# Graph attention in fp32 on one core: sums folded on VectorE, and one projection by row groups for each unit

### Which function is being tuned?

```python
# x: (8, 1024, 64), adj: (1024, 1024) of zeros and ones
def gat_layer(x, graph, W, b):
    h = x @ W
    s = jnp.einsum('bnd,bmd->bnm', h, h) * graph
    s = jnp.where(s == 0.0, NEG_INF, s)
    a = jax.nn.softmax(s, axis=2)
    return jnp.einsum('bnm,bmd->bnd', a, h) + b
heads = jax.vmap(lambda W, b: gat_layer(flow_x, graph, W, b))(Wh, bh)
cat = jnp.moveaxis(heads, 0, 2).reshape(B, N, H * D)
x = jax.nn.leaky_relu(cat, negative_slope=0.01)
out = gat_layer(x, graph, W_out, b_out)
return jax.nn.leaky_relu(out, negative_slope=0.01)
```

### What was edited?

Sums of `cc` 0: ScalarE copies the lower half, and VectorE adds it to the upper half in PSUM, 256 queries into each half of the partitions. Sums of `cc` 1: each half of the partitions holds 256 queries, summed over all eight tiles, and ScalarE copies 256 columns. The inverses are written in the same order, spread by four transposes for both `cc`, and applied by one multiplication. Two matmuls, one on each half of the rows, project into banks 6 and 7, and one ScalarE instruction takes both. Both matmuls for the next y, the copies of its upper part by ScalarE and the subtractions by VectorE move to tiles 0 to 3, and the turning back for the output layer is spread over eight units. In the last unit the leaky step is made by VectorE.

```diff
 # ScalarE
+                act.wait_ge(s("pv"), 8 * v + 4 * cc + 12)
+                if cc == 0:
+                    act.activation(low_sum[F:P, :], ps[F:P, 6, :], ACT.Copy).then_inc(s("osum"), 1)
+                else:
+                    act.wait_ge(s("normed"), v + 1)
+                    act.activation(osum[:, QUART:HALF], ps[:, 6, 0:QUART], ACT.Copy).then_inc(s("osum"), 1)
-                act.activation(osum[:, cc, :], ps[:, 6, :], ACT.Copy).then_inc(s("osum"), 1)
...
-                    act.activation(zc[:, cc, :], ps[:, 7, :], ACT.Identity, ...)
+                    act.activation(zc[:].rearrange("p c (g n) -> p g c n", g=2), ps[:, 6:8, :].rearrange("p g (c n) -> p g c n", c=2), ACT.Identity, ...)
...
+                    if t == 1 and not last:
+                        take_y(v + 1, 0)
+                    if t == 3 and not last:
+                        take_y(v + 1, 1)
+                    if t == 4 and not first:
+                        take_sum(v - 1, 1)
+                    if t == 6 and not first:
+                        take_proj(v - 1, prev_out)
                     if t < 7:
                         exp(v, t + 1)
                     elif not last:
                         exp(v + 1, 0)
+                    if t == 0 and not first:
+                        take_sum(v - 1, 0)
 # TensorE
-                    for i in range(2):
-                        last = nc.tensor.matmul(ps[i * F:i * F + F, 6, :], xs[:, 2 * part + i, :], pt[:, 2 * part + i, :], start=(part == 0), stop=(part == 3), skip_group_check=True)
+                    for m in (2 * part, 2 * part + 1):
+                        for g in range(2):
+                            last = nc.tensor.matmul(ps[g * F:g * F + F, 6, 0:QUART], xs[:, m, :], pt[:, m, g * QUART:g * QUART + QUART], start=(m == 0), stop=(m == T - 1), skip_group_check=True)
...
-                    last = nc.tensor.transpose(ps[:, 7, i * P:i * P + P], rinv[:, 4 * cc + i:4 * cc + i + 1].to_broadcast([P, P]), ident[:])
+                    last = nc.tensor.transpose(ps[:, 7, i * P:i * P + P], rinv[:, i * P:i * P + P], ident[:])
...
-                nc.tensor.matmul(ps[:, 7, :], (fold if out_unit else w2)[:], onorm[:], start=True, stop=True).then_inc(s("projected"), 1)
+                for g in range(2):
+                    rows = slice(g * F, g * F + F)
+                    last = nc.tensor.matmul(ps[:, 6 + g, :], (fold if out_unit else w2)[rows, :], onorm[rows, :], start=True, stop=True)
+                last.then_inc(s("projected"), 1)
...
-                    if t >= 6:
-                        weigh(v, 0, t - 6, o)
+                    if t == 7:
+                        weigh(v, 0, 0, o)
+                        weigh(v, 0, 1, o)
...
+                    if t == 0 and not last:
+                        pe.wait_ge(s("y_out"), 2 * v + 2)
+                        if not first:
+                            pe.wait_ge(s("z"), v)
+                        make_y(v + 1, 0, next_out)
+                    if t == 2 and not last:
+                        pe.wait_ge(s("y_out"), 2 * v + 3)
+                        make_y(v + 1, 1, next_out)
+                    if t == 4 and not first:
+                        repeat_inverse(v - 1)
                     if t == 5 and not first:
+                        project(v - 1, prev_out)
 # VectorE
+                where = rinv[:].rearrange("p (c i g f) -> p c g i f", c=2, g=2, f=F)[:, cc]
+                total = sums[:, 4 * cc:4 * cc + 4].rearrange("p (g i) -> p g i", g=2)
+                nc.vector.reciprocal(where, total.unsqueeze(3).to_broadcast([P, 2, 2, F])).then_inc(s("rinv"), 1)
+            def fold_sum(v):
+                dve.wait_ge(s("osum"), 3 * v + 2)
+                dve.wait_ge(s("normed"), v + 1)
+                for g in range(2):
+                    cols = slice(g * QUART, g * QUART + QUART)
+                    last = nc.vector.tensor_tensor(osum[g * F:g * F + F, 0:QUART], ps[0:F, 6, cols], low_sum[F:P, cols], ALU.add)
+                last.then_inc(s("osum"), 1)
...
+                    if t == 0 and not first:
+                        fold_sum(v - 1)
+                    if t == 1 and not last:
+                        take_y(v + 1, 0)
+                    if t == 2 and not first:
+                        invert(v - 1, 1)
+                    if t == 3 and not last:
+                        take_y(v + 1, 1)
                     if t >= BY_DMA:
                         copy(v, t)
+                    if t == 4 and not first:
+                        normalise(v - 1)
 # GpSimd: both halves of the leaky step follow sum_parts(v, b); they stood before and after it
```

More of the change, by code:

```diff
@@ L41 @@
 HALF = 512
+QUART = 256
 WCOL = 2 * P + 2
@@ L171, in residual_graph_layers @@
         sums = sb("sums", [P, T])
-        rinv = sb("rinv", [P, T])
+        rinv = sb("rinv", [P, HALF])
         cur_scale = sb("cur_scale", [P, 1])
-        osum = sb("osum", [P, 2, HALF])
+        osum = sb("osum", [P, HALF])
         onorm = sb("onorm", [P, HALF])
+        low_sum = sb("low_sum", [P, HALF])
         w2 = sb("w2", [P, P])
         zc = sb("zc", [P, 2, HALF])
-        zm = sb("zm", [P, 2, HALF])
+        zm = sb("zm", [P, HALF])
         cat = sb("cat", [P, HEADS, N])
@@ L470, in take_sum, with take_proj @@
             def take_sum(v, cc):
-                act.wait_ge(s("pv"), 4 * (2 * v + cc) + 12)
-                act.wait_ge(s("normed"), 2 * v + cc + 1)
-                act.activation(osum[:, cc, :], ps[:, 6, :], ACT.Copy).then_inc(s("osum"), 1)
-            def take_proj(v, cc, out_unit):
-                act.wait_ge(s("projected"), 2 * v + cc + 2)
-                act.wait_ge(s("cat"), 2 * v + cc + 1)
+                act.wait_ge(s("pv"), 8 * v + 4 * cc + 12)
+                act.nop(nofuse=True)
+                if cc == 0:
+                    act.activation(low_sum[F:P, :], ps[F:P, 6, :], ACT.Copy).then_inc(s("osum"), 1)
+                else:
+                    act.wait_ge(s("normed"), v + 1)
+                    act.nop(nofuse=True)
+                    act.activation(osum[:, QUART:HALF], ps[:, 6, 0:QUART], ACT.Copy).then_inc(s("osum"), 1)
+            def take_proj(v, out_unit):
+                act.wait_ge(s("projected"), v + 2)
+                act.wait_ge(s("cat"), 2 * v + 2)
                 act.nop(nofuse=True)
                 if out_unit:
-                    act.activation(zc[:, cc, :], ps[:, 7, :], ACT.Identity, scale=z_scale[:], bias=b_out[:]).then_inc(s("z"), 1)
+                    act.activation(zc[:].rearrange("p c (g n) -> p g c n", g=2), ps[:, 6:8, :].rearrange("p g (c n) -> p g c n", c=2), ACT.Identity, scale=z_scale[:], bias=b_out[:]).then_inc(s("z"), 1)
                 else:
-                    act.activation(zc[:, cc, :], ps[:, 7, :], ACT.Identity, scale=1.0 / XS, bias=bh[:, bass.ds(v % HEADS, 1)]).then_inc(s("z"), 1)
+                    act.activation(zc[:].rearrange("p c (g n) -> p g c n", g=2), ps[:, 6:8, :].rearrange("p g (c n) -> p g c n", c=2), ACT.Identity, scale=1.0 / XS, bias=bh[:, bass.ds(v % HEADS, 1)]).then_inc(s("z"), 1)
             def take_y(v, cc):
@@ L506, in take_back, with unit @@
                 act.activation(x2[:, b], ps[:, 7, :].bitcast(FP16), ACT.Copy).then_inc(s("h_x2"), 1)
-            def unit(v, first=False, last=False, out_unit=False, h_batch=None, prev_out=None, next_out=None, back=()):
+            def unit(v, first=False, last=False, out_unit=False, h_batch=None, prev_out=None, next_out=None, back=None):
                 prev_out = out_unit if prev_out is None else prev_out
                 for t in range(T):
-                    for t_back, b in back:
-                        if t == t_back + 1:
-                            take_back(b)
+                    if t == 4 and back is not None:
+                        take_back(back)
                     if t < BY_DMA:
                         hi(v, t)
[L516 to L530, removed]
+                    if t == 1 and not last:
[4 more added lines that the diff above has]
+                        take_sum(v - 1, 1)
+                    if t == 4 and h_batch is not None:
+                        take_h(h_batch, 0)
+                        take_h(h_batch, 1)
+                    if t == 6 and not first:
+                        take_proj(v - 1, prev_out)
                     if t < 7:
@@ L534, in unit @@
                         exp(v + 1, 0)
+                    if t == 0 and not first:
+                        take_sum(v - 1, 0)
                     if t >= BY_DMA:
                         copy(v, t)
[L538 to L542, removed]
             act.wait_ge(s("x1_ready"), 2)
             act.sem_inc(s("probs"), 2)
-            act.sem_inc(s("osum"), 1)
+            act.sem_inc(s("z"), 1)
             def take_x_t(b):
@@ L574, in _ @@
             v0 = B * HEADS
[L575 to L581, removed]
+            unit(v0 - 1, next_out=True, back=0)
+            unit(v0, out_unit=True, prev_out=False, back=1)
```

(153 more changed lines are left out.)

### Where does the old version spend its time?

The page is one execution under the profiler, slowest core; times in us unless marked ns, Lnnn a source line. Parts: engine busy times, 40 slices in busy tenths (PEclk is TensorE's granted clock), DMA queues, the critical chain, the costliest instruction groups (busy, mean ns, idle before and its releaser), DMA issues.

```text
span 2161.5 us, 38577 instructions
## 1 busy us (share of the span) xinstructions
PE 1935.6 (90%) x9575; PEld 961.7 (44%) x9582; DVE 1511.9 (70%) x2686; ACT 1552.9 (72%) x2406; POOL 1381.4 (64%) x824
## 2 busy tenths in 40 slices
PE   7887666299999999999999999999999999999994
PEld 4443222144444544544454454454445445444442
DVE  4459996767766776776777677677767767766676
ACT  3114444388888887888888788788878878887883
POOL 0118996257766676777667667667766766776673
PEclk9989998599999999999999999999999999999997
DMA  8000000055455444545445444544544554454443
GB/s 222 12 1 0 0 0 2 10 93 102 78 97 93 83 93 85 94 85 98 89 78 101 84 87 92 99 81 82 105 85 78 98 97 79 91 99 79 84 92 64
DMA packets 635425, 166.91 MB, mean 77 GB/s; under 512 B 631920, under 2 KB 633200, under 8 KB 635376
## 3 DMA queue, kind: packets, MB, share of 16 engines
q1 hardware_dynamic: 629824, 165.10, 40.2%
q10 hardware_dynamic: 5552, 1.20, 0.4%
HBM read 13.13 MB, written 2.10 MB: 7 GB/s over the span
## 4 chain that ended last, share of the span: by engine, by line
PE 72%; DVE 8%; issue 8%; POOL 4%; ACT 3%; SPq 2%; DMA 2%; DVEq 1%; ACTq 0%; POOLq 0%
PE ps L832 17%; PE ps L845 12%; PE ps L861 11%; PE ps L865 11%; PE ps L879 6%; PE ps L872 3%; PE ps L897 3%; PE ps L644 2%; POOL adjT L1574 2%; DVE pt L1398 2%; PE ps L886 2%; POOL tmp_d L1570 2%; DVE onorm L1409 2%; PE ps L887 1%; ACT probs L451 1%
## 5 line engine op out<-in xcount | busy, mean ns | idle before, releaser
L1386 DVE CUSTOM_DVE_ANT_0 masked<-ps,adj_mask,cur_scale 128x1024 f32<-128x1024 f32 x576 | 738.7, 1282 | 433.8 <-PE ps L832 298.4
L1619 POOL TENSOR_TENSOR d_lo<-probs,d_hi 128x1024 f16<-128x1024 f32 x288 | 615.0, 2135 | 230.8 <-ACT d_hi L460 206.3
L1611 POOL TENSOR_SCALAR zm<-zc 128x512 f32<-128x512 f32 x144 | 276.6, 1921 | 321.5 <-issue 261.7
L832 PE MATMUL ps<-ax,y_hi 128*128 (+1 forms) x1152 | 345.0, 381 | 1.9 <-ACT ax L549 1.1
L832 PE MATMUL ps<-ax,y_lo 128*128 (+1 forms) x1152 | 344.8, 381 | 0.0
L451 ACT ACTIVATE probs<-masked,neg_max 128x1024 f32<-128x1024 f32 x288 | 330.3, 1147 | 4.1
L845 PE MATMUL ps<-ident,probs 128*128 128x128 f32 x2304 | 303.4, 275 | 28.2 <-DVE pt L1398 26.1
L451 ACT ACTIVATE probs<-masked,shift 128x1024 f32<-128x1024 f32 x288 | 327.2, 1136 | 0.8 <-DVE shift L1390 0.5
L460 ACT ACTIVATE d_hi<-probs 128x1024 f16<-128x1024 f32 x288 | 304.2, 1056 | 21.7 <-issue 1.2
L845 PEld LDWEIGHTS ps<-ident,probs 128*128 128x128 f32 x2304 | 265.0, 141 | 105.2 <-DVE pt L1398 55.5
L865 PE MATMUL ps<-pt,xs 128*64 128x512 f32 x1152 | 278.4, 602 | 5.5
(11 more groups left out here) (253 smaller groups left out, 2417.1 us busy)
## 6 DMA issues: line engine op xcount, KB each, us to landing
pt_hi<-d_hi SPq DMA_TRANSPOSE x288, 3.2
pt_lo<-d_lo SPq DMA_TRANSPOSE x288, 3.3
adjT<-in_adjT SPq DMA_DIRECT2D x8, 512.0 KB, 6.7
tmp_d<-in_adj SPq DMA_DIRECT2D x8, 512.0 KB, 4.4
x_nat<-in_x SPq DMA_DIRECT2D x8, 256.0 KB, 8.0
out<-x SPq DMA_DIRECT2D x4, 512.0 KB, 4.5
mask_t<-in_HT SPq DMA_DIRECT2D x2, 256.0 KB, 4.3
w_all<-in_WhT ACTq DMA_DIRECT2D x2, 256.0 KB, 6.1
```

Source lines behind the costliest of these rows:

```text
L832: last = nc.tensor.matmul(ps[:, 2 * (t % 2) + c, :], at(y, v % 2, slice(t * P, t * P + P)), at(ax, batch_of(v, out_unit), slice(c * HALF, ...
L1386: nc.vector.tensor_tensor_reduce(out=masked[:, t % 2, :], in0=ps[:, 2 * (t % 2):2 * (t % 2) + 2, :].rearrange("p a b -> p (a b)"), in1=adj ...
L1611: g.tensor_scalar(zm[:, cc, :], zc[:, cc, :], 0.0, -0.99, ALU.min, ALU.mult).then_inc(s("zm"), 1)
L1619: g.tensor_tensor(d_lo[:, t, :], probs[:, t, :], d_hi[:, t, :], ALU.subtract).then_inc(s("d_lo"), 1)
```

### How long did it take before?

| | before |
|---|---|
| median of three runs | 2160.45 us |
| the profiled execution: its time, its span | 2163.55 us, 2161.5 us |
| mean granted TensorE clock, share of full speed | 0.966 |
| busy TensorE (PE) | 1935.6 us, 90% |
| busy VectorE (DVE) | 1511.9 us, 70% |
| busy ScalarE (ACT) | 1552.9 us, 72% |
| busy GpSimd (POOL) | 1381.4 us, 64% |
| chain that ended last, by engine | PE 72%, DVE 8%, issue 8%, POOL 4%, ACT 3% |

### What was expected?

The prediction took TensorE to set the time in the attention stage, busy 388.14 of 400 us. From 2160 us it took 104 us of saved work and added 29 us for the chain: 2085 us, range 2035 to 2155.

### Did it help?

Run time went up by 0.95%.

The changed kernel takes 2180.47 us (median of four runs, 2179.34 to 2184.82), against 2160.57 us for the kernel before beside it: 1.0095 times as long, with a 95% interval of 1.0077 to 1.0112. It is slower by about 20 us, or 1%: clear of the noise, but small.

A forecast was written before the change was run, and what follows sets the result against it.

The forecast's parts named there:

- ScalarE saves a little, VectorE gains a little; neither bounds: Attention stage: the change's effect on ScalarE and VectorE work was called small, and no time was charged for it.
- TensorE's saving: Each of 72 units drops four transposes (0.49 us) and one projection (0.96 us): 1.45 us a unit, 104 us in all.
- the two projections on 64 rows each would run together: The remaining projection, split into two 64-row matmuls into two banks, costs one projection because the row groups overlap.
- the second weighing in twice as many, half as long instructions would cost nothing: Second weighing on TensorE: same columns, records of 0.11 us in place of 0.23, so nothing charged.
- The feared end near 2345 us: Short weighing records don't overlap and keep 0.23 us each: 3.6 us a unit, 260 us more; slower was given 0.14.
- The chain of copy and folding: Before the second weighing, ScalarE copies the lower half (0.6 us), VectorE adds twice (0.7 us): charged 0.4 us a unit, 29 us.

### Why was the prediction wrong?

The prediction was 2085 us, faster, with a range up to 2155; the kernel took 2180.47 us, 1% longer than before. The main cause is the reciprocal of the row sums. The change writes it over 256 columns, and so it takes 1.75 us on VectorE in place of 0.17 us, twice a unit, 227 us more over 72 units. With the 4 row sums inverted alone and then spread by a copy, and everything else of the change kept, the kernel took 2087.92 us, 92 us less than the change as made.

- The step that failed is the one that put the added work beside TensorE at nothing: "ScalarE saves a little, VectorE gains a little; neither bounds". The diff showed the reciprocal with an output of 256 columns, and no term of the sum priced it. VectorE's busy time grew by 207.5 us (1511.9 to 1719.4). Nor was the place looked at: ScalarE's next exponential reuses the buffer of row sums and waits for the reciprocal, 2.6 us a unit. All that follows on ScalarE is late by it, and TensorE stood idle 105 us longer (225.9 to 330.8), which took more than the 89 us of work that it saved.
- TensorE's saving was right in kind and mis-sized. The claim was 104 us less work from four transposes and one projection fewer in each unit. TensorE's busy time fell by 89 us (1935.6 to 1846.4). The pair of projections takes 1.06 us rather than 0.96, and the transposes dropped are worth about 0.44 us rather than 0.49; that leaves 1.30 us a unit, 94 us. Where the other 5 us are is open.
- That the two projections on 64 rows each would run together was right: four records from 1227.02 to 1228.08 us, against 1.0 us for the two records of one projection over all rows.
- That the second weighing in twice as many, half as long instructions would cost nothing was right: 1.82 us for sixteen records where eight took 1.81. The feared end near 2345 us by this way did not come about.
- The chain of copy and folding was charged 0.4 us a unit, 29 us. In the change as made the second weighing waited 1.3 us a unit for it; with the short inverse 0.55 us. So the term was a little small by itself, and the reciprocal made the rest.

With the short inverse the kernel came within 3 us of the forecast, but that is partly luck: in place of 104 us less work and 29 us more waiting, TensorE had 92 us less work (1935.6 to 1843.4) and 16.5 us more idle time (225.9 to 242.4), and the two errors cancel.

That the wait matters, and not only the occupied time, was shown by two buffers of row sums, taken by turns: with the wide reciprocals kept, the kernel then took 2133.25 us, 47 us less, and TensorE's idle time fell by 65 of the 88 us that the short inverse took away. Moving ScalarE's copy of the lower half ahead of an exponential gave back less than 1% (2165.88 us): the wait for the folded sum fell from 71.2 to 25.0 us in 1300 us, and that for probabilities rose from 24.7 to 48.7 us. About half of the wait moved from one consumer to the other.

The wide reciprocal put alone into the kernel before cost about 4 us (2167.21 against 2163.09 us). There TensorE stayed busy 1259 of 1300 us (1261 before), and its idle time over the span was 228 us against 226. The same 227 us of VectorE time that cost almost nothing there took back the whole gain here. Why they hide in the one kernel and not in the other is argued from the timelines and not shown by a run of its own: the change had relieved the engine behind which they hid, and had put one more ScalarE and VectorE step between TensorE's two weighings.

### What carries over to other kernels?

Where a diff widens the output of an operation, price that operation anew from a row of its own kind at its new width; an instruction that was too small to show on the page can become one of the costliest, as the reciprocal did here (251 us, second on VectorE). If values are to be repeated, invert the few and spread them by a copy (0.82 us on average here, in place of 1.75). When the engine that sets the time is relieved, look at what its neighbours did in its shadow, and above all at a buffer that an engine may only overwrite when a slower step has read it.

### What did the runs show of the hardware?

The reciprocal on VectorE is slow by column: 1746 ns over 256 columns and 170 ns over 4, about 6.25 ns for each further column ((1746 - 170) / 252). The subtraction that makes the lower part of y takes 0.69 us for 512 columns, overhead included, so at most 1.35 ns a column. The Trainium skill, "VectorE: DVE Perf Modes", section "First, the fixed hardware budget", says that the reciprocal runs as an iterative divide with a repeat count of 8. It gives no time; the slope measured here agrees with an operation that needs several steps for each column.

The copy that spread the short inverse took 0.29 us at one place of the unit and 0.86 us at the other (VectorE's timeline of the run with the short inverse):

```profile
1230.90 0.29 DVE L1393 COPY rinv<-rshort 128x256 f32<-128x256 f32 x1
...
1241.75 0.86 DVE L1393 COPY rinv<-rshort 128x256 f32<-128x256 f32 x1
```

GpSimd, in the same run:

```profile
1238.22 6.40 POOL L1619 TENSOR_TENSOR d_lo<-probs,d_hi 128x1024 f16<-128x1024 f32 x3
```

The long copy fell into a row of three GpSimd subtractions of about 2.13 us each; the second of them ends near 1242.48 us (1238.22 + 2 x 2.13), 0.1 us before the copy does (1242.61). The Trainium skill, "SBUF — State Buffer", section "SBUF: two separate sides", says that VectorE and GpSimd share a port pair as an exclusive lock: of a VectorE operation in a two-port mode and a GpSimd operation, the one that starts first has it for the whole instruction, and the other waits. The times agree with that; no run here took GpSimd's work away to show it.
